# Filler matmuls in the recurrence: also beside the last three steps of odd blocks, and four instead of eight in each block's last step

## The chip, the cores and the metric

The kernel runs on the 8 cores of one Trainium2 chip. Every core runs the same program; the time is the device time of the slowest core, in microseconds (us). A core has five engines that work side by side and meet through semaphores: TensorE (PE; PEld is its weight load), VectorE (DVE), ScalarE (ACT), GpSimd (POOL) and SyncE (SP, which issues DMAs). TensorE's granted clock has two levels in this trace, shown as 1.00 (2.4 GHz) and 0.50 (1.2 GHz).

## What is computed

A two-layer decoder on 16 sequences of 128 tokens with 128 channels. The change lies in one of its six parts, a recurrence over the 128 tokens of each sequence:

```
def step(W, x_t):                        # W: [16, 128, 128], x_t: [16, 128]
    pre = jnp.einsum('boi,bi->bo', W, x_t)
    y_t = jax.nn.sigmoid(pre)
    dW = jnp.einsum('bo,bi->boi', y_t, x_t) - (y_t ** 2)[..., None] * W
    return W + lr * dW, y_t              # lr = 1/128
_, m_traj = lax.scan(step, W_init, jnp.swapaxes(X, 0, 1))
x = _layernorm(x + jnp.swapaxes(m_traj, 0, 1))
```

Before it stands an attention with 16 heads and a layer norm, behind it a gated feed-forward, two more attentions and a mixture of experts.

## The kernel before

Each core computes the first attention and the recurrence for all 16 sequences (its own two first), and what follows for its own two. The recurrence never forms W. It works on Gram products of the tokens, in 16 blocks (`NBLK`) of 8 steps (`C`), 128 tokens in all; in a tile of 128 partitions by 16 columns each step treats all sequences at once. Blocks are counted from 0; `k` is the block, `j = k % 2`, so that `j == 0` is an even block.

Inside a block each step is a chain of two engines. ScalarE takes the sigmoid (L927, tile `rec_YC`), VectorE makes the next step's argument with a scan (L1001, `rec_PN`), ScalarE takes the sigmoid of that, and so on. Beside it ScalarE squares the sigmoid (L932) and copies it (L933), and VectorE decays the later rows of the block and the coefficients `CF` (L993) and adds the products with the block's own Gram values (L1013, L1025, L1029).

At the end of a block the last decay of `CF` (it counts `fin_ready`) releases TensorE: a transpose of the coefficients (L836), ScalarE's copy of it (L922, `cTk`), and the products with the near Gram values, first for two steps (L840) and then for the other six (L841). VectorE adds them to the far part: L981 gives the first step's argument, L982 and L985 the rest. With L981 the next block starts.

TensorE has more work inside a block, none of which the steps of that block wait for. In an even block it transposes `U` (L846), waits for ScalarE's copy of that after step 1 (L938, `ut_kept`), accumulates a product into `rp` (L855), makes two Gram products for later blocks (L810), and then runs fillers beside steps 4 to 7. In an odd block it adds the start values into `rp` (L817, L818), from block 3 on then 16 products of kept rows with Gram values (L881, each issued as two matmuls, with the transpose L846 behind the second), waits for `ut_kept` and accumulates L885. Odd blocks from 1 to 13 have no fillers. Block 15 has nothing but fillers, beside all 8 steps. `rp` is read by the next blocks.

A filler is a product of a zero bf16 tile with itself (`still`), 128 columns wide, that nobody reads (L139, `keep_clock`). It is written to `np1`, the bank that L841 uses at the block's end. `beside_steps` waits for the sigmoid of a step and issues eight of them. TensorE executes its matmuls in the order of the program, so what is behind a filler waits until it has been issued.

Of the kernel before, what the change touches and what calls it, by code (L numbers as in the profile page):

```python
# [16 lines left out]
B, S, D = 16, 128, 128  # L17
# [21 lines left out]
C = 8  # L39
# [14 lines left out]
def need(eng, sem, value):  # L54

    if value <= 0:
        return
    eng.wait_ge(sem, value)

def decoder_program(nc, a, out):
    with ExitStack() as ctx:
# [74 lines left out]
        def keep_clock(bank_ap, times, columns=4 * P):  # L137
            for _ in range(times):
                nc.tensor.matmul(bank_ap, still[:, 0:P], still[:, 0:columns], start=True, stop=True)  # L139
# [395 lines left out]
        def recurrence(XTt, YT, more_loads):  # L535
# [23 lines left out]
            with ExitStack() as scope:  # L559
# [20 lines left out]
                with ExitStack() as inner:  # L580
# [10 lines left out]
                    @block.sync  # L591
                    def _(sp):
                        sp.dma_start(same[:], a["same"]).then_inc(c_loaded, 16)
                        for dst, name in more_loads:
                            sp.dma_start(dst[:], a[name]).then_inc(moe_landed, 16)
                        sp.wait_ge(c_loaded, 16)

                        sp.wait_ge(far_gram_kept, quads)
                        for k in range(1, NBLK):
                            sp.dma_start(gstore[k], GF[C * k:C * k + C, C * k:C * k + C, :]).then_inc(g_stored[k > GFIRST], 16)  # L600
# [121 lines left out]
                def lps(what, shape):  # L722
                    return scope.enter_context(nc.psum_tensor(f"rec_{what}", shape, F32))
# [15 lines left out]
                np1, utp = lps("np1", [P, D]), lps("utp", [P, D])  # L739
# [7 lines left out]
                def blocks(eng, slot):  # L747
                    for k in range(NBLK):
                        slot(k, k % 2)
# [54 lines left out]
                @block.tensor  # L804
                def _(pe):
                    def grams(k, j):
                        need(pe, gram_kept, k - 1)
                        if k == 1:
                            pe.wait_ge(gb_kept, 1)
                        nc.tensor.matmul(gp[j][:, 0:3 - j, :], XTt[:, C * k:C * k + C, :].rearrange("p t b -> p (t b)"),  # L810
                                         XTt[:, C * k + C:C * k + (4 - j) * C, :], start=True, stop=True).then_inc(gram_ready, 1)

                    pe.wait_ge(prod_ready, 1)
                    nc.tensor.matmul(gbp, lrs[:], prod[:], start=True, stop=True).then_inc(gb_ready, 1)

                    def w0x(t):
                        nc.tensor.matmul(rp[:], identR[:], W0X[0][:, :, t], start=True, stop=False, skip_group_check=True)  # L817
                        return nc.tensor.matmul(rp[:], identR[:], W0X[1][:, :, t], start=False, stop=False, skip_group_check=True)  # L818

                    w0x(slice(0, 2 * C)).then_inc(rpb_ready, 1)  # L820
                    grams(0, 0)

                    def beside_steps(k, steps):
                        for s in steps:

                            pe.wait_ge(y_ready, C * k + s + 1)
                            keep_clock(np1[:], 8, D)

                    def slot(k, j):
                        first_pair = k < 2  # L830
                        after_a_block = not (first_pair and k == 0)
                        if after_a_block:

                            pe.wait_ge(fin_ready, C * k)
                            pe.wait_ge(cy_ready, C * k)
                            nc.tensor.transpose(ctp, coefs(1 - j, slice(1, 1 + C)).rearrange("p s b -> p (s b)"),  # L836
                                                ident[:]).then_inc(ct_ready, 1)
                            pe.wait_ge(masked_ready, k)
                            pe.wait_ge(ct_kept, k)
                            nc.tensor.matmul(np0, cTk[:, 1 - j, :], gm[1 - j][:, 0, 0:2 * B], start=True, stop=True).then_inc(near_ready, 1)  # L840
                            nc.tensor.matmul(np_rest, cTk[:, 1 - j, :], gm[1 - j][:, 0, 2 * B:], start=True, stop=True).then_inc(near_ready, 1)  # L841
                        def transpose_u():

                            pe.wait_ge(u_ready, k)
                            need(pe, ut_kept, k - 1)
                            nc.tensor.transpose(utp[:], U[:].rearrange("p s b -> p (s b)"), ident[:]).then_inc(ut_ready, 1)  # L846

                        if j == 0:
                            if after_a_block:
                                transpose_u()  # L850
                            if after_a_block:

                                pe.wait_ge(t0_ready, k)
                                pe.wait_ge(ut_kept, k)
                                nc.tensor.matmul(rp[:, :, C:2 * C], uTk[:, 1, :], gm[1][:, 1, :].rearrange("p (t b) -> p b t", b=B),  # L855
                                                 start=False, stop=True, skip_group_check=True).then_inc(rpb_ready, 1)
                            grams(k + 1, 1)
                            if k < NBLK - 2:
                                grams(k + 2, 0)
                            if after_a_block:  # L860

                                pe.wait_ge(rest_ready, RESTS * k + 1)
                                beside_steps(k, range(4, C))
                            return
                        if k == NBLK - 1:

                            pe.wait_ge(rest_ready, RESTS * k + 1)
                            beside_steps(k, range(0, C))
                            return
                        if first_pair:  # L870
                            transpose_u()

                        pe.wait_ge(t0_ready, k)
                        ins = w0x(bass.ds(C * k + C, 2 * C))
                        if not first_pair:
                            for half_ in ut_landed:
                                pe.wait_ge(half_, 8 * (k - 1))
                            for b in range(B):
                                if b == 2:
                                    transpose_u()  # L880
                                ins = nc.tensor.matmul(rp[:, b, :], UT[:, b, :], GF[:, C * k + C:C * k + 3 * C, b],  # L881
                                                       start=False, stop=False, skip_group_check=True)
                        ins.then_inc(far_ready, 1)
                        pe.wait_ge(ut_kept, k)
                        nc.tensor.matmul(rp[:], uTk[:, 0, :], gm[0][:, 1:3, :].rearrange("p h (t b) -> p b (h t)", b=B),  # L885
                                         start=False, stop=True, skip_group_check=True).then_inc(rp_ready, 1)

                    blocks(pe, slot)

                @block.scalar  # L890
# [925 lines left out]
```

## Time and profile before

| | us |
|---|---|
| median of 3 runs | 549.72 (549.67 to 549.86) |
| the profiled execution | 548.99 |
| its span, slowest core (core 5) | 547.2 |
| spans of all cores | 542.0 to 547.2 |
| busy on core 5: PE, DVE, ACT, POOL | 458.0, 405.5, 384.6, 136.9 |

The span is the time from the first to the last instruction of a core; around it lie 1.8 us of the execution. Matmuls are pipelined and their ends are modelled in the profile, so that a row with several of them gives their spacing better by the start of what follows than by its own end. Times in the rows are us from the start of the span; ns are marked in the column heads.

### The profile page before, as it was taken

How to read it: one execution, taken by the hardware profiler on the slowest of the kernel's cores; microseconds unless marked ns; L12 is line 12 of the kernel's file. 1: busy time of each engine (PE TensorE's matmuls, PEld its weight loads, DVE VectorE, ACT ScalarE, POOL GpSimd, SP SyncE). 2: the span in 40 equal slices, each digit the busy share in tenths (PEclk: the TensorE clock that was granted, in tenths of full speed). 3: DMA queues.
4: the chain of work that ended last, by engine and by line, in shares of the span. 5: the costliest groups of instructions: out<-in, count | busy, mean ns of one | idle time of the engine just before them, and what ended most of it. 6: DMA issues, size and time to landing. Idle time of an engine off the chain costs nothing. (4 is left out here: it accounts for less than half of the span.)

```text
span 547.2 us, 10207 instructions; the slowest of 8 cores (542.0 to 547.2 us)
## 1 busy us (share of the span) xinstructions
PE 458.0 (84%) x2459; PEld 354.7 (65%) x2459; DVE 405.5 (74%) x2014; ACT 384.6 (70%) x1392; POOL 136.9 (25%) x164
## 2 busy tenths in 40 slices
PE   5999999999999999874556878678688189898995
PEld 2787888888888888654335666567463146465894
DVE  1699888999898989654587878788777866262765
ACT  2699999999999999750566666666645538382762
POOL 0235334443433323341111011111103760000000
PEclk8899999999999999987657765777579669897899
DMA  8870000000000000052311122122000000000000
GB/s 163 219 238 1 1 1 2 1 2 0 2 0 2 0 2 1 1 176 83 116 41 54 47 86 88 44 87 84 2 2 0 0 1 1 0 2 1 0 2 10
DMA packets 9123, 21.42 MB, mean 39 GB/s; under 512 B 2508, under 2 KB 5384, under 8 KB 8296
## 3 DMA queue, kind: packets, MB, share of 16 engines
q1 hardware_dynamic: 8984, 20.25, 12.6%
q10 hardware_dynamic: 80, 0.52, 0.4%
q8 instruction: 20, 0.33, 0.3%
q14 instruction: 39, 0.32, 0.2%
HBM read 19.79 MB, written 0.19 MB: 37 GB/s over the span
## 5 line engine op out<-in xcount | busy, mean ns | idle before, releaser
L394 ACT ACTIVATE a_P<-a_E,a_least 128x128 f32<-128x128 f32 x256 | 99.9, 395 | 0.0
L241 POOL TENSOR_TENSOR a_P<-a_P,a_rl 128x512 f32<-128x512 f32 x64 | 66.6, 1040 | 122.2 <-DVE a_rl L485 122.2
L492 DVE CUSTOM_DVE_ANT_0 a_E<-a_sp,causal 128x128 f32<-128x128 f32 x256 | 57.9, 281 | 0.5 <-PE a_sp L146 0.5
L927 ACT ACTIVATE rec_YC<-rec_PN 128x32 f32<-128x32 f32 x128 | 29.8, 233 | 38.9 <-DVE rec_PN L1001 27.7
L444 DVE TENSOR_TENSOR a_ZL<-a_zp,a_ZH 128x512 fp32r<-128x512 f32 x57 | 39.4, 692 | 18.3 <-ACT a_ZH L380 16.4
L394 ACT ACTIVATION_READ_ACCUMULATOR a_P<-a_E,a_least 128x1 f32 x256 | 49.0, 191 | 0.0
L511 DVE TENSOR_TENSOR a_PTL<-a_tp,a_PTH 128x512 fp32r<-128x512 f32 x64 | 43.5, 680 | 3.2 <-ACT a_PTH L420 3.0
L523 DVE TENSOR_TENSOR a_OL<-a_op,a_OH 128x512 fp32r<-128x512 f32 x64 | 43.5, 680 | 1.0 <-ACT a_OH L426 1.0
L426 ACT CAST a_OH<-a_op 128x512 fp32r<-128x512 f32 x64 | 37.8, 590 | 6.0 <-PE a_op L146 3.1
L329 PE MATMUL a_tp<-ident,a_P 128*128 128x128 f32 x256 | 38.5, 272 | 0.7 <-POOL a_P L241 0.7
L420 ACT CAST a_PTH<-a_tp 128x512 fp32r<-128x512 f32 x64 | 37.8, 591 | 0.3 <-PE a_tp L329 0.3
L329 PEld LDWEIGHTS a_tp<-ident,a_P 128*128 128x128 f32 x256 | 31.7, 141 | 9.2 <-POOL a_P L241 1.5
L380 ACT CAST a_ZH<-a_zp 128x512 fp32r<-128x512 f32 x57 | 33.4, 586 | 2.2 <-PE a_zp L146 2.1
L993 DVE SCALAR_TENSOR_TENSOR rec_CF<-rec_sq,rec_CF 128x16 f32<-128x16 f32 (+7 forms) x128 | 29.0, 226 | 7.3 <-ACT rec_sq L932 7.1
L1001 DVE TENSOR_TENSOR_SCAN rec_PN<-rec_YC,rec_W 128x64 f32<-128x64 f32 x112 | 31.3, 280 | 2.2 <-ACT rec_YC L927 2.2
L932 ACT ACTIVATE rec_sq<-rec_YC 128x16 f32<-128x16 f32 x128 | 29.5, 230 | 4.2
L772 POOL TENSOR_TENSOR rec_U<-rec_CF,rec_RA 128x128 f32<-128x128 f32 x14 | 6.4, 458 | 103.4 <-DVE rec_RA L977 103.4
L139 PEld LDWEIGHTS rec_np<-still 128*128 128x128 bf16 x288 | 25.5, 130 | 8.9 <-issue 4.4
L144 PE MATMUL a_op<-a_PTH,a_XSH 128*128 128x512 f32 x64 | 30.8, 481 | 0.3 <-DVE a_PTL L511 0.2
L1125 POOL TENSOR_TENSOR rstd<-rstd,half 128x4 f32<-128x4 f32 (+1 forms) x8 | 7.1, 890 | 88.9 <-DVE rstd L1581 64.1
L139 PE MATMUL rec_np<-still 128*128 128x128 bf16 x288 | 27.5, 277 | 1.8 <-ACT rec_YC L927 1.2
L144 PE MATMUL a_sp<-a_ZH,a_XH 128*128 128x512 f32 x64 | 25.4, 397 | 0.7 <-DVE a_ZL L444 0.7
(331 smaller groups left out, 1351.0 us busy)
## 6 DMA issues: line engine op xcount, KB each, us to landing
rec_GW<-gstore SPq DMA_DIRECT2D x15, 512.0 KB, 4.3
DWT<-in_dwT SPq DMA_DIRECT2D x1, 1664.0 KB, 9.1
GP<-in_gpT SPq DMA_DIRECT2D x1, 1664.0 KB, 10.6
UP<-in_upT SPq DMA_DIRECT2D x1, 1664.0 KB, 14.1
CTXT<-in_ctxT SPq DMA_DIRECT2D x1, 1024.0 KB, 7.4
XT<-in_xT SPq DMA_DIRECT2D x1, 768.0 KB, 10.1
rec_UT<-rec_uTk SPq DMA_DIRECT2D x12, 64.0 KB
CTXT<-in_wk ACTq DMA_DIRECT2D x1, 512.0 KB, 6.0
```

The costliest lines, as they stand in the source:

```text
L139: nc.tensor.matmul(bank_ap, still[:, 0:P], still[:, 0:columns], start=True, stop=True)
L144: nc.tensor.matmul(out_ap, lh, rh, start=start, stop=False)
L241: nc.gpsimd.tensor_tensor(Pb[:, n % 3], Pb[:, n % 3], rl[:, n % 2, :].unsqueeze(2).to_broadcast([P, HU, S]), ALU.mult).then_inc(pn_ready, 1)
L329: ins = nc.tensor.transpose(tp[n % 2][:, h, :], Pb[:, n % 3, h, :], ident[:])
L380: nc.scalar.copy(ZH[:, m // 4 % 2, m % 4], z_bank(m)[:]).then_inc(zh_ready, 1)
L394: ins = nc.scalar.activation(Pb[:, n % 3, h, :], Eb[:, n % 2, h, :], ACT.Exp, scale=-1.0, bias=least[:, n % 2, h:h + 1], accum_out=total[: ...
L420: nc.scalar.copy(PTH[:, n % 2], tp[n % 2][:]).then_inc(pth_ready, 1)
L426: nc.scalar.copy(OH[:, n // 4 % 2, :, n % 4, :], op[n % 2][:]).then_inc(oh_ready, 1)
L444: nc.vector.tensor_tensor(ZL[:, m // 4 % 2, m % 4], z_bank(m)[:], ZH[:, m // 4 % 2, m % 4].bitcast(F32), ALU.subtract).then_inc(zl_ready, 1)
L492: ins = nc.vector.tensor_tensor_reduce(Eb[:, n % 2, h, :], sp[n % 2][:, h, :], nmask[:], 1.0, MOST, ALU.add, ALU.min, accum_out=least[:, n ...
L511: nc.vector.tensor_tensor(PTL[:, n % 2], tp[n % 2][:], PTH[:, n % 2].bitcast(F32), ALU.subtract).then_inc(ptl_ready, 1)
L523: nc.vector.tensor_tensor(OL[:, n // 4 % 2, :, n % 4, :], op[n % 2][:], OH[:, n // 4 % 2, :, n % 4, :].bitcast(F32), ALU.subtract).then_in ...
```

## The change

Two places of TensorE's program change. In the last step of a block (`s == C - 1`) `beside_steps` issues 4 fillers in place of 8: this holds for the even blocks 2 to 14 and for block 15. And odd blocks 1 to 13, which had none, get fillers beside steps 5, 6 and 7 (8, 8 and 4), issued behind L885. In all there are 396 fillers in place of 288. No other engine's program changes.

```
                             pe.wait_ge(y_ready, C * k + s + 1)
-                            keep_clock(np1[:], 8, D)
+                            keep_clock(np1[:], 4 if s == C - 1 else 8, D)
...
                         pe.wait_ge(ut_kept, k)
                         nc.tensor.matmul(rp[:], uTk[:, 0, :], gm[0][:, 1:3, :].rearrange("p h (t b) -> p b (h t)", b=B),
                                          start=False, stop=True, skip_group_check=True).then_inc(rp_ready, 1)
+                        beside_steps(k, range(5, C))
```

## Rows read from the trace of the kernel before

**Rows 1.** Spans of the cores, and the mean granted TensorE clock.
```profile
core 2: 546.7 us, clock 0.860
...
core 5: 547.2 us, clock 0.859
```

**Rows 2.** The page's costliest groups: busy, mean ns of one, idle before, releaser.
```profile
L927 ACT ACTIVATE rec_YC<-rec_PN 128x32 f32<-128x32 f32 x128 | 29.8, 233 | 38.9 <-DVE rec_PN L1001 27.7
```

**Rows 3.** Timeline of core 5, end of block 3: start, us, engine line [idle before].
```profile
297.45 0.29 DVE L993 SCALAR_TENSOR_TENSOR rec_CF<-rec_sq,rec_CF 128x128 f32<-128x128 f32 x1 [0.44 <-ACT rec_sq L932]
...
297.80 0.47 PE L836 MATMUL rec_ctp<-ident,rec_CF 128*128 128x128 f32 x1 [2.29 <-DVE rec_CF L993]
...
299.43 0.19 DVE L981 TENSOR_TENSOR rec_PN<-rec_ctp,rec_t 128x16 f32<-128x16 f32 x1 [1.21 <-PE rec_ctp L840]
...
300.38 0.23 ACT L927 ACTIVATE rec_YC<-rec_PN 128x32 f32<-128x32 f32 x1
```

**Rows 4.** Timeline of core 5, end of block 4 and start of block 5.
```profile
306.37 0.45 PEld L139 LDWEIGHTS rec_np<-still 128*128 128x128 bf16 x8 [0.34 <-ACT rec_YC L927]
...
306.66 0.29 DVE L993 SCALAR_TENSOR_TENSOR rec_CF<-rec_sq,rec_CF 128x128 f32<-128x128 f32 x1 [0.44 <-ACT rec_sq L932]
...
307.01 0.33 PE L836 MATMUL rec_ctp<-ident,rec_CF 128*128 128x128 f32 x1
...
308.28 0.19 DVE L981 TENSOR_TENSOR rec_PN<-rec_ctp,rec_t 128x16 f32<-128x16 f32 x1 [0.84 <-PE rec_ctp L840]
...
308.55 0.51 PE L881 MATMUL rec_rp<-rec_GF,rec_UT 128*128 128x16 f32 x4
...
309.09 0.23 ACT L927 ACTIVATE rec_YC<-rec_PN 128x32 f32<-128x32 f32 x1
```

**Rows 5.** Timeline of core 5, end of block 6.
```profile
321.61 3.34 PEld L139 LDWEIGHTS rec_np<-still 128*128 128x128 bf16 x31 [0.20 <-issue]
...
324.06 0.29 DVE L993 SCALAR_TENSOR_TENSOR rec_CF<-rec_sq,rec_CF 128x128 f32<-128x128 f32 x1 [0.45 <-ACT rec_sq L932]
...
324.92 0.14 PEld L836 LDWEIGHTS rec_ctp<-ident,rec_CF 128*128 128x128 f32 x1
```

**Rows 6.** Timeline of core 5, end of block 8.
```profile
341.91 0.29 DVE L993 SCALAR_TENSOR_TENSOR rec_CF<-rec_sq,rec_CF 128x128 f32<-128x128 f32 x1 [0.45 <-ACT rec_sq L932]
...
342.42 0.14 PEld L836 LDWEIGHTS rec_ctp<-ident,rec_CF 128*128 128x128 f32 x1
```

**Rows 7.** Timeline of core 5, TensorE in the odd blocks 3, 5 and 7.
```profile
291.19 3.27 PE L881 MATMUL rec_rp<-rec_GF,rec_UT 128*128 128x16 f32 x28
...
294.30 1.20 PE L885 MATMUL rec_rp<-rec_gm,rec_uTk 128*128 128x256 f32 x2
...
312.89 1.20 PE L885 MATMUL rec_rp<-rec_gm,rec_uTk 128*128 128x256 f32 x2
315.43 0.48 PE L836 MATMUL rec_ctp<-ident,rec_CF 128*128 128x128 f32 x1 [1.33 <-DVE rec_CF L993]
...
330.29 1.44 PE L881 MATMUL rec_rp<-rec_GF,rec_UT 128*128 128x16 f32 x6
...
331.56 1.20 PE L885 MATMUL rec_rp<-rec_gm,rec_uTk 128*128 128x256 f32 x2
...
333.33 0.48 PE L836 MATMUL rec_ctp<-ident,rec_CF 128*128 128x128 f32 x1 [0.57 <-DVE rec_CF L993]
```

**Rows 8.** Windows of core 5: length, PE, PEld, DVE, ACT, POOL busy, PEclk, DMA, GB/s.
```profile
290.50:294.10 3.60, 3.60 (x35) 3.60 (x34) 3.35 (x25) 2.46 (x13) 0.30 (x1) 1.00 0.02 5
294.20:297.70 3.50, 1.31 (x4) 0.58 (x3) 3.02 (x22) 2.52 (x13) 0.00 (x0) 0.50 0.39 101
...
301.30:304.40 3.10, 3.10 (x10) 2.08 (x11) 3.10 (x26) 1.95 (x10) 0.00 (x0) 0.50 0.43 129
304.50:307.00 2.50, 1.99 (x30) 1.48 (x27) 1.80 (x12) 1.71 (x10) 0.00 (x0) 1.00 0.22 69
...
398.00:403.30 5.30, 5.30 (x51) 5.25 (x51) 5.27 (x41) 3.42 (x18) 0.00 (x0) 0.50 0.00 0
```

More of the change, by code:

```diff
@@ L826, in beside_steps @@
                             pe.wait_ge(y_ready, C * k + s + 1)
-                            keep_clock(np1[:], 8, D)
+                            keep_clock(np1[:], 4 if s == C - 1 else 8, D)
                     def slot(k, j):
@@ L886, in slot @@
                                          start=False, stop=True, skip_group_check=True).then_inc(rp_ready, 1)
+                        beside_steps(k, range(5, C))
                     blocks(pe, slot)
```

## The prediction

> **What bounds the kernel now.** First the spans of the cores: the time is that of the slowest core, core 5 with 547.2 us, and core 2 is only 0.5 us behind it [rows 1]. Next the page's costliest groups. The change lies in the recurrence alone, some 140 us of the span, and there the clock of the work is a chain of two engines: VectorE's scan (L1001), ScalarE's sigmoid (L927), scan again, 8 times a block; the sigmoid's own idle time ends with the scan [rows 2]. TensorE sets nothing inside a block. It comes onto the path once per block, at its end: the last decay (L993) releases the transpose (L836), its copy, the near products, and these release L981, the first step of the next block.
>
> So the next view is the timeline of two block ends. At the end of odd block 3 the clock is at its lower level: the decay ends at 297.74, L981 starts at 299.43, which is 1.69 us, and the second sigmoid starts 0.95 us after L981 [rows 3]. At the end of even block 4 it is at the upper level: 306.95 to 308.28, 1.33 us, and the second sigmoid comes 0.81 us after [rows 4]. One block end at the upper level instead of the lower is therefore worth 0.36 + 0.14 = 0.50 us. The seven ends of odd blocks 1 to 13 on core 5 are all like the first of these, so there is at most 7 x 0.50 = 3.5 us to win.
>
> **What the change adds: 140 fillers behind the last product of an odd block.** Seven odd blocks (1 to 13) get 8 + 8 + 4 = 20. In order on TensorE they stand behind the accumulation L885 and in front of the next transpose L836. One takes 0.45/8 = 0.056 us at the upper level [rows 4] and 3.34/31 = 0.108 us at the lower [rows 5]: 20 take 1.1 or 2.15 us. Where L885 is done before the sigmoid of step 5, they run in their steps, the last four end about 0.5 us after that step's sigmoid and the decay about 0.65 us after it, so they cost nothing; the cover is the last step's own decay. Block 3 is such a case: its L885 starts at 294.30, 3.4 us before the decay's end [rows 7, 3].
>
> Where L885 comes late, all 20 run in one piece and the transpose waits for them. L885 is late when the clock falls during the 32 products with the kept rows (L881). At the upper level they follow each other every (294.30 - 291.19)/28 = 0.111 us, at the lower every (331.56 - 330.29)/6 = 0.21 us [rows 7]. With L885 at 331.56, its two parts 0.75 us (an estimate from its 1.20 us, whose end is pipelined) and 2.15 us of fillers, TensorE is free at 334.46, where the transpose now starts at 333.33: +1.1 us. For block 5 the same sum is 312.89 + 2.9 = 315.79 against 315.43: +0.35 [rows 7]. The other five odd blocks of core 5 are early: 0. Were the clock history unchanged, the additions would cost this core **+1.45 us**.
>
> **What the change takes away: four fillers in step 7 of the seven even blocks and of block 15**, 32 in all. They matter only where the queue of fillers reaches past the decay. After block 6, 31 of them run back to back at the lower level and the transpose's weights load at 324.92 where the decay ended at 324.35: 0.57 us late [rows 5]. After block 8 it is 342.42 against 342.20, 0.22 us [rows 6], and the end of block 14 repeats that with 0.25 us; the other four ends are not late (0.06 us, as in [rows 4]). Four fillers at 0.108 us are 0.43 us, so the gain is 0.43 + 0.22 + 0.25 = **-0.9 us**. Those at the upper level, and those of block 15, lie beside the step's ScalarE and VectorE work and give nothing.
>
> **What moves: the clock.** The windows show when it rises and falls. It was 0.50 while TensorE worked on L855, grams and fillers without a pause from 301.3 to 304.4, and 1.00 from there; but from 398.0 to 403.3 it stayed at 0.50 under 5.3 us of unbroken work before it rose [rows 8]. It fell at 294.2 after 3.6 us of L881 in which TensorE counts as fully busy [rows 8]. So L881 does not hold it up. The new tail of an odd block, L885 and 20 fillers, is 0.75 + 2.15 = 2.9 us of dense work, close to the 3.1 us of the first stretch and well short of the second: it will have the clock up at some odd ends, not at all. I take three of seven, as the tail lies between a stretch that was enough and one that was not: **-1.5 us** (bounds 0 and -3.5).
>
> **Rule and row.** TensorE counts as fully busy from 290.5 to 294.1, and the granted clock is down from 294.2 [rows 8]. The Trainium skill, "TensorE: Matmul & The Clock Gate", section "Why this matters for your kernels", says that one keeps the full clock by leaving no long idle gap between bursts of matmuls. By that rule the new tails close the gap that is left in odd blocks, every odd end is at the upper level, and the change is a plain gain: 545.3, as in rival 1. By the row it is not, and the sum below stands. The trace shows no clock that stays up because the engine counts as busy.
>
> **The price of the same feedback.** Today the clock rises near the end of each even block and what it then gives is spent on the block end and on L881. A clock raised in the odd tail falls again in the even block, whose transpose and near products leave gaps, and the shorter even tail (28 fillers for 32) has to raise it anew. If it comes up earlier, it also falls earlier, and the next odd block has its 32 L881 at the lower level. The bounds for such a block, counted from L981: L881 starts 0.27 us after it [rows 4]; wholly low, 0.27 + 32 x 0.21 + 0.2 for the transpose between them = 7.2 us, L885 to 7.95, fillers to 10.1, where the transpose would start at 7.3 (315.43 less 308.28 in block 5 [rows 4, 7], plus the 0.14 of a low start): +2.8 us. Half low, after a high start: 0.27 + 16 x 0.111 + 16 x 0.21 + 0.2 = 5.6, L885 to 6.35, fillers to 8.5, against 7.15: +1.35. I take the middle, 2.1 us, and two such blocks among the 56 odd blocks that have fillers on whichever of the eight cores ends last: **+4.2 us** (bounds 0 and, for four wholly low ones, 11.2). Two is a choice: today the clock falls within L881 in two of the six odd blocks of core 5 that have it and at its end or just behind it in the other four, so a small shift decides, and of eight cores the worst one counts.
>
> Nothing waits for the fillers by a semaphore; each odd block gains three waits on a sigmoid already needed by the chain. What is queued behind them is only the next block's transpose, and that is the price above. No DMA is issued or moved.
>
> **Sum.** -0.9 + 1.45 - 1.5 + 4.2 = +3.25 us. The profiled execution took 548.99 us (span 547.2 and 1.8 around it), so 552.2; the median shown is 549.72, 0.73 higher, and with it the forecast is **553.0 us**.
>
> **Rivals.**
>
> 1. *The clock is held* (faster). The odd tail raises the clock, the even tail has it before it is spent, and L881 always begins high. Then all seven odd ends win 0.50, no L885 is late, 20 fillers take 1.1 us beside the steps: 549.72 - 3.5 - 0.9 = 545.3; with four of seven and one late L885, 548. For it: the tail of 2.9 us is nearly as long as the 3.1 us after which the clock rose. Against: the clock fell at the end of a stretch of L881. It decides from the point where no core has an odd block that begins low. 0.16.
>
> 2. *No feedback* (same). The clock's history stays as it is: -0.9 + 1.45, less one odd end, 549.8. For it: on core 5 five odd blocks have an early L885. Against: 2.9 us of new dense work cannot leave it untouched. That the change does nothing is in this case too. 0.14.
>
> 3. *The loss repeats* (slower still). One core falls into a pattern in which each odd block begins low: four blocks at 2.8 less 0.9 is +10.3, so 560. For it: a late transpose shifts the next blocks too, so the state can repeat. Against: behind L855 and the grams, an even tail of 28 fillers is still a longer dense stretch than the one that was enough in [rows 8]. 0.20.
>
> The forecast itself (one to three low blocks on the slowest core) gets 0.50; its own range is 549.72 - 0.95 + 2.1 = 550.9 for one to 555.1 for three.
>
> **How the numbers follow.** Faster by over 0.2% (1.1 us, about what this kernel's measurement can tell from no change) is rival 1: 0.16. Within it is rival 2: 0.14. Slower are the forecast and rival 3: 0.70. The range 548.0 to 558.5 leaves out the better part of rival 1 and the worse half of rival 3, some 0.2 together.
>
> **What would show it.** Right: in odd blocks, on some core, L139 stands directly in front of L836 and the transpose starts 1 to 3 us after the decay, with L881 spaced 0.21 us from the block's start; at even ends the transpose never waits over 0.2 us; some odd ends take 1.33 us. Wrong: every L836 within 0.1 us of its decay on all cores (rival 1 or 2, told apart by the clock at the odd ends), or the delay at even ends instead. The weakest step is the count of low blocks; the prices stand on rows.

## The result and the profile after

| kernel | median of runs, us | lowest to highest |
|---|---|---|
| before | 549.34 (9 runs) | 547.89 to 549.86 |
| changed | 556.15 (9 runs) | 552.43 to 558.30 |

The ratio is 1.012 with a 95% interval of 1.0098 to 1.0142: 6.8 us slower, where the forecast was 553.0 us. The profiled execution took 554.94 us. It and one other run are left out of the ratio, because cores 0 to 3 (or 4 to 7) came out longer as a group; late block ends, spread unevenly over the cores, are enough for that here, as the rows below show.

The spans of the changed kernel, beside [rows 1]:

```profile
core 0: 542.0 us, clock 0.882
core 1: 549.0 us, clock 0.862
core 2: 553.2 us, clock 0.854
core 3: 553.0 us, clock 0.856
core 4: 541.8 us, clock 0.882
core 5: 539.9 us, clock 0.897
core 6: 544.6 us, clock 0.880
core 7: 551.3 us, clock 0.856
```

One program has taken two courses. Cores 0, 4 and 5 end at 539.9 to 542.0 us, no later than the earliest core before the change (542.0 of 542.0 to 547.2), core 6 at 544.6; cores 1, 2, 3 and 7 end at 549.0 to 553.2. Which cores are the long ones changes from run to run, but none of the nine runs is without: 29 of their 72 cores have a mean clock under 0.87, as the four long cores above have, from one to four in each run. The time is that of the slowest core.

On core 2, the slowest, this is the timeline from the end of block 4 to that of block 5; the lines behind L885 have moved by one (L994 is the decay that was L993, L982 the first step that was L981). It answers to [rows 4] and [rows 7].

```profile
303.59 0.29 DVE L994 SCALAR_TENSOR_TENSOR rec_CF<-rec_sq,rec_CF 128x128 f32<-128x128 f32 x1 [0.44 <-ACT rec_sq L933]
...
303.93 0.33 PE L836 MATMUL rec_ctp<-ident,rec_CF 128*128 128x128 f32 x1 [0.25 <-DVE rec_CF L994]
...
305.20 0.19 DVE L982 TENSOR_TENSOR rec_PN<-rec_ctp,rec_t 128x16 f32<-128x16 f32 x1 [0.83 <-PE rec_ctp L840]
...
305.47 0.51 PE L881 MATMUL rec_rp<-rec_GF,rec_UT 128*128 128x16 f32 x4
...
307.81 4.21 PE L881 MATMUL rec_rp<-rec_GF,rec_UT 128*128 128x16 f32 x19
...
311.87 1.20 PE L885 MATMUL rec_rp<-rec_gm,rec_uTk 128*128 128x256 f32 x2
...
312.01 0.29 DVE L994 SCALAR_TENSOR_TENSOR rec_CF<-rec_sq,rec_CF 128x128 f32<-128x128 f32 x1 [0.44 <-ACT rec_sq L933]
...
312.88 2.32 PE L139 MATMUL rec_np<-still 128*128 128x128 bf16 x20
...
314.99 0.42 PE L836 MATMUL rec_ctp<-ident,rec_CF 128*128 128x128 f32 x1
...
316.48 0.19 DVE L982 TENSOR_TENSOR rec_PN<-rec_ctp,rec_t 128x16 f32<-128x16 f32 x1 [2.85 <-PE rec_ctp L840]
```

The last decay of block 5 ends at 312.30. The transpose starts at 314.99, since twenty fillers stand in front of it: they come 0.105 us apart (2.11 us from the first to the transpose) behind an L885 that started only 0.43 us before that decay ended. L885 is late because the last 19 of the L881 came (311.87 - 307.81)/19 = 0.214 us apart. A transpose on time starts 0.05 to 0.06 us after the decay (here 303.93 against 303.88), so this end is 2.64 us late. The six ends of blocks 3 to 13 on this core are late by 1.08, 2.64, 1.98, 0.86, 2.01 and 1.20 us, 9.8 us together; on cores 1, 3 and 7 the late ends give 7.1, 6.1 and 6.7 us, and on each of these cores four of them are over 0.5 us late. Before the change no odd end is late on any core.

The same stretch on core 0, which took the other course:

```profile
303.56 0.33 PE L836 MATMUL rec_ctp<-ident,rec_CF 128*128 128x128 f32 x1 [0.25 <-DVE rec_CF L994]
...
305.59 3.31 PE L881 MATMUL rec_rp<-rec_GF,rec_UT 128*128 128x16 f32 x28
...
308.74 1.20 PE L885 MATMUL rec_rp<-rec_gm,rec_uTk 128*128 128x256 f32 x2
...
309.75 2.32 PE L139 MATMUL rec_np<-still 128*128 128x128 bf16 x20
...
311.63 0.29 DVE L994 SCALAR_TENSOR_TENSOR rec_CF<-rec_sq,rec_CF 128x128 f32<-128x128 f32 x1 [0.44 <-ACT rec_sq L933]
...
311.98 0.33 PE L836 MATMUL rec_ctp<-ident,rec_CF 128*128 128x128 f32 x1
...
313.24 0.19 DVE L982 TENSOR_TENSOR rec_PN<-rec_ctp,rec_t 128x16 f32<-128x16 f32 x1 [0.83 <-PE rec_ctp L840]
```

Here L881 is 0.112 us apart, L885 starts 3.2 us before the decay's end, the fillers run beside the steps, the transpose is on time, and from the decay's end (311.92) to L982 it takes 1.32 us where the odd ends of before took 1.69 [rows 3].

The granted clock goes with it. Windows of core 2 from the end of block 4 on, columns as in [rows 8]:

```profile
302.50:305.90 3.40, 2.54 (x24) 2.03 (x25) 2.08 (x12) 2.35 (x12) 1.15 (x2) 1.00 0.02 5
305.90:309.30 3.40, 3.40 (x18) 3.40 (x18) 3.40 (x27) 2.34 (x14) 0.00 (x0) 0.50 0.00 0
309.30:312.30 3.00, 3.00 (x14) 3.00 (x15) 2.53 (x18) 2.20 (x12) 0.00 (x0) 0.50 0.00 0
```

The same of core 0:

```profile
301.70:305.10 3.40, 2.50 (x26) 1.82 (x25) 2.06 (x13) 2.22 (x11) 1.04 (x2) 1.00 0.31 98
305.10:308.50 3.40, 3.40 (x34) 3.40 (x33) 3.39 (x24) 2.37 (x13) 0.11 (x1) 1.00 0.00 0
```

On core 0 the clock stays at its upper level over the even end and all of L881. On core 2 it is lost at 305.9, 0.4 us after L881 began, and it stays at 0.50 although TensorE counts as busy for every one of the next 6.4 us.

Even ends of core 2, after block 6 and after block 8, which answer to [rows 5] and [rows 6]:

```profile
323.33 0.29 DVE L994 SCALAR_TENSOR_TENSOR rec_CF<-rec_sq,rec_CF 128x128 f32<-128x128 f32 x1 [0.44 <-ACT rec_sq L933]
...
323.67 0.33 PE L836 MATMUL rec_ctp<-ident,rec_CF 128*128 128x128 f32 x1 [0.24 <-DVE rec_CF L994]
...
342.61 0.29 DVE L994 SCALAR_TENSOR_TENSOR rec_CF<-rec_sq,rec_CF 128x128 f32<-128x128 f32 x1 [0.44 <-ACT rec_sq L933]
...
343.19 0.40 PE L836 MATMUL rec_ctp<-ident,rec_CF 128*128 128x128 f32 x1
```

The first is on time, the second 0.23 us late. All even ends of this core together are late by 0.68 us, where they were late by 1.29 us on the same core before.

Last, the recurrence (from its first argument to its last decay) and all that follows it, on core 2 after the change:

```profile
257.87:408.40 150.53, 121.97 (x755) 100.96 (x754) 113.11 (x766) 92.22 (x462) 18.92 (x29) 0.65 0.21 59
408.40:553.20 144.80, 116.25 (x607) 80.02 (x607) 85.75 (x405) 75.67 (x198) 27.54 (x31) 0.85 0.01 2
```

and before it:

```profile
260.82:403.75 142.93, 105.79 (x647) 82.69 (x646) 113.01 (x766) 92.33 (x462) 18.94 (x29) 0.64 0.21 62
403.75:546.70 142.95, 112.85 (x608) 77.94 (x607) 85.68 (x404) 75.43 (x198) 27.53 (x31) 0.90 0.01 2
```

The recurrence grew by 7.6 us: 9.8 of late odd ends, less 0.6 at the even ends, less three odd ends raised by 0.50, which gives 7.7. The stages behind it grew by 1.85 us without any edit in them; their granted clock fell from 0.90 to 0.85. The recurrence began 2.95 us earlier, which is within what the cores of one run differ by (255.9 to 261.8 before) and is not the change's. The sum, 7.6 + 1.85 - 2.95 = 6.5, is the 546.7 to 553.2 of this core.

### The profile page after: what moved, and what is told of

Its sections match the earlier page's. It is cut to its first block and busy times, and to the rows that moved or that the text cites. A ratio compares the mean times of both kernels' runs of the same rounds, so it can differ in the third digit from the quotient of the medians.

```text
span 553.2 us, 10423 instructions; the slowest of 8 cores (539.9 to 553.2 us)
## 1 busy us (share of the span) xinstructions
PE 477.2 (86%) x2567; PEld 374.2 (68%) x2567; DVE 406.1 (73%) x2014; ACT 385.0 (70%) x1392; POOL 137.1 (25%) x164
## 5 line engine op out<-in xcount | busy, mean ns | idle before, releaser
L139 PEld LDWEIGHTS rec_np<-still 128*128 128x128 bf16 x396 | 38.1, 138 | 17.2 <-ACT rec_YC L928 6.2
L139 PE MATMUL rec_np<-still 128*128 128x128 bf16 x396 | 42.6, 294 | 6.1 <-ACT rec_YC L928 5.6
L994 DVE SCALAR_TENSOR_TENSOR rec_CF<-rec_sq,rec_CF 128x16 f32<-128x16 f32 (+7 forms) x128 | 29.2, 228 | 7.3 <-ACT rec_sq L933 7.1
L881 PEld LDWEIGHTS rec_rp<-rec_GF,rec_UT 128*128 128x128 f32 x192 | 34.1, 277 | 0.0
L881 PE MATMUL rec_rp<-rec_GF,rec_UT 128*128 128x16 f32 x192 | 34.0, 325 | 0.0
```

## The experiments

The explanations that were tested are called theories in the expectations; A to C stood before the first run, D and E came after runs 1 to 4. They are: A, the queue: with the tails in place, a late L885 puts twenty fillers in front of the transpose; B, the halving in the even blocks loses by itself; C, the clock falls for another reason than the 16-column products L881; D, the two edits together: with odd tails, the upper clock that has to last through L881 is the one that the even tail brings, and four fillers fewer shorten it; E, block 15 and the later stages. Every run was timed against the kernel before on the same chip, and the ratios are to that. From here on a late end is one whose transpose starts over 0.5 us later than on time, and an odd end is counted at the upper level when it takes under 1.5 us without its delay.

**1. The halving alone.** No call behind L885.

```
-                            keep_clock(np1[:], 8, D)
+                            keep_clock(np1[:], 4 if s == C - 1 else 8, D)
```

> Only the halving in step 7 (even blocks and block 15), no fillers in odd blocks. Theory A (the loss is the 20 fillers that stand between a late L885 and the transpose L836): the loss is gone; no transpose at an odd end has L139 directly in front of it, the delays at even ends fall from up to 0.6 us to below 0.2, the time is 0.9 us under to 1.5 us over that of before (the shorter even tail may raise the clock later, so that an odd block begins low now and then). Rival B (the loss is the shorter even tail, after which odd blocks begin at the lower clock): most of the loss stays, 4 us or more over before.

Measured: 549.87 us, ratio 1.0009 (0.9997 to 1.0020). B falls. The recurrence is 141.4 to 142.2 us long on every core, where it was 141.7 to 143.0, with no late odd end; the even ends' delay has gone from 0.7 to 1.4 us down to 0.1 to 0.4. The stages behind it take 144.3 us on seven of the cores, against 142.9 on five of them before, and give the microsecond back. The clock of this kernel comes up again with runs 9 to 11.

**2. The odd tails alone.** Behind L885 8, 8 and 4 as in the change, everywhere else 8.

```
+                            keep_clock(np1[:], 4 if s == C - 1 and k % 2 and k < NBLK - 1 else 8, D)
...
+                        beside_steps(k, range(5, C))
```

> Only the odd tails (8, 8 and 4 fillers), the even blocks and block 15 with 8 in step 7 as before. Theory A: the loss stays, 3 to 8 us over before, with transposes 1 to 3 us behind the decay at odd ends, and delays at even ends as before (0.2 to 0.6 us). Rival B (the halving does it): within 1 us of before.

Measured: 546.72 us, ratio 0.9953 (0.9934 to 0.9972): faster than either kernel. A alone had expected the loss to stay, and missed: the tails, which carry all the late ends in the changed kernel, gain when the even blocks keep their 8. No core has more than one late odd end, 47 of the 56 odd ends are at the upper clock, and the recurrence takes 138.9 to 141.9 us. Core 2 at the end of block 4 and through the next L881:

```profile
301.60:305.00 3.40, 2.72 (x31) 2.04 (x28) 2.06 (x13) 2.30 (x11) 1.12 (x2) 1.00 0.04 12
305.00:308.30 3.30, 3.30 (x33) 3.30 (x31) 3.29 (x24) 2.29 (x13) 0.03 (x1) 1.00 0.00 0
```

**3. and 4. L881 made wide.** Each of the products with kept rows gets 128 columns in place of 16, zeros for the other seven sequences, so that the sums are the same; GpSimd copies the Gram values into the wide tile, between the zeros, once per odd block. Run with the change and with the kernel before.

```
-                                ins = nc.tensor.matmul(rp[:, b, :], UT[:, b, :], GF[:, C * k + C:C * k + 3 * C, b],
+                                first_col = half_cols * (b // 8)
+                                zeros = half_cols * (b + 1) - 2 * C - 2 * C * (b % 8)
+                                ins = nc.tensor.matmul(flat[:, first_col:first_col + half_cols], UT[:, b, :], GZ[:, zeros:zeros + half_cols],
```

> The changed kernel, but each product L881 is 128 columns wide in place of 16: its moving operand is a copy of the same Gram values with zeros for the seven other sequences of its half, so that nothing but zeros is added to their columns; GpSimd makes the copy a block ahead. Spacing expected unchanged (0.111 us at the upper level, 0.21 at the lower), as other 128-column products of the same type show it. Theory A with its cause (L881 does not hold the clock, because 16 columns are little work): the clock stays up through L881 in most blocks, L885 comes early, the odd tails fit into their steps, and the transpose is within 0.1 us of the decay at most odd ends: 2 to 4 us under before. Rival C (the clock falls for another reason than L881's narrow products): as the changed kernel, 5 us or more over before.

> The kernel before with L881 widened in the same way, no other edit. Theory A: the clock stays up longer in odd blocks, so that some odd ends are at the upper level (1.33 us in place of 1.69) and no L885 is late: 0.5 to 2.5 us under before. Rival C: no change, within 0.5 us of before.

Measured: 548.82 us, ratio 1.0000 (0.9988 to 1.0013), with the change; 548.92, 1.0008 (0.9996 to 1.0020), without. With nothing else altered but GpSimd's copy the loss of the changed kernel is gone, and with it every odd end that was over 0.5 us late (19 of 56 before the widening, none after). This is core 2 of the changed kernel with wide products, end of block 4 and L881 of block 5 again:

```profile
302.50:305.90 3.40, 2.36 (x20) 1.86 (x21) 2.06 (x12) 2.31 (x12) 1.14 (x2) 0.92 0.04 7
305.90:309.30 3.40, 3.40 (x20) 3.40 (x20) 3.40 (x26) 2.38 (x13) 0.00 (x0) 0.58 0.00 0
309.30:312.30 3.00, 3.00 (x28) 2.46 (x27) 2.52 (x19) 2.17 (x13) 0.00 (x0) 1.00 0.00 0
```

Even here the clock is lost before 305.9, where the first L881 starts; but it is back before 309.3, in the middle of L881, where in the changed kernel it stayed at 0.50 through all the rest of the narrow products. In run 4 the wide products keep the clock: from the first L881 to L885 it takes 3.68 us in all six blocks of six cores (the other two are told at the end), where the kernel before took over 3.7 us, up to 5.4, in 23 of 48. So C falls. Run 3 was expected 2 to 4 us under the kernel before and is not; what takes its gain is told with run 12, on a kernel without the halving.

**5. and 6. The halving split.** Odd tails in both; the halving in the even blocks 2 to 14 only, and in block 15 only.

```
+                            keep_clock(np1[:], 4 if s == C - 1 and k < NBLK - 1 else 8, D)
...
+                            keep_clock(np1[:], 4 if s == C - 1 and k % 2 else 8, D)
```

> The changed kernel, but block 15 keeps 8 fillers in step 7; even blocks 2 to 14 have 4 there, odd tails 8, 8 and 4. Theory D (the two edits harm each other: with odd tails the high clock that is to carry the next L881 must come from the even tail, and four fewer fillers there shorten it to half, so that L881 goes low and the 20 fillers of that odd block stand in front of its transpose): the loss stays, 4 to 7 us over before, with transposes 1 to 3 us late at odd ends. Rival E (the loss is block 15's: the clock at the end of the recurrence and what the last stages take): within 2 us of the kernel with odd tails alone, some 2 us under before.

> Odd tails of 8, 8 and 4, even blocks with 8 in step 7 as before, block 15 with 4. Theory D: no odd block goes low, the recurrence takes some 137 to 139 us as with odd tails alone; the time is 1 to 3 us under before, at most 1.5 us over that of odd tails alone for the last stages. Rival E: 5 us or more over before.

Measured: 555.80 us, ratio 1.0097 (1.0060 to 1.0133), and 546.60, 0.9961 (0.9946 to 0.9975). E falls; the loss is in the even blocks. Run 5 has 18 late odd ends over its eight cores, run 6 has 4.

**7. Eight everywhere.** The tails with 8, 8 and 8, and no halving.

```
                             keep_clock(np1[:], 8, D)
...
+                        beside_steps(k, range(5, C))
```

> Odd tails of 8, 8 and 8, everything else as before (8 everywhere). Theory D: as odd tails of 8, 8 and 4, some 2.5 us under before: at the upper level four more fillers take 0.22 us and the last step's decay hides them; where an odd end is low they cost up to 0.4 us there. If the number in the tail alone decided, it would lose as the changed kernel does.

Measured: 548.28 us, ratio 0.9995 (0.9982 to 1.0009). The clock is held as in run 2 (50 odd ends at the upper level), but four more fillers in the odd blocks' last step reach past the decay: on the cores with no end over 0.5 us late, the odd ends still add up to 1.1 to 1.6 us, and two cores reach 3.0 with one or two late ones. The recurrence of these cores is 139.2 to 140.8 us, where cores without a late end took 138.9 to 139.0 in run 2, and the stages behind it take 142.6 to 142.9 us where run 2 has 141.7 to 141.9 on seven cores. So the last four fillers of the odd tail cost a little, and it is the halving in the even blocks that loses; how far the fall from run 2's ratio is theirs, and how far that of the later stages, is not separated.

**8. The odd tails alone, with wide products.**

> Odd tails of 8, 8 and 4, 8 in every other place, and L881 widened to 128 columns with zeros. Theory D: the clock now stands on three legs (tail, tail, L881); no L881 goes low on any core, odd ends are at the upper level nearly everywhere, the recurrence takes 137 to 138.5 us on all cores; in all 2 to 4 us under before, unless the last stages take back 1.4 us, as they did with the widened kernels so far. Against it: as with the widened changed kernel, within 1 us of before.

Measured: 550.10 us, ratio 1.0008 (0.9991 to 1.0024). No odd end is late on any core and L881 takes 3.68 us in all 48 places, but the gain of run 2 is gone. What took it is told with run 12.

**9. to 11. How much, and where.** Odd tails and 8 in block 15 in all three. Run 9: 6 fillers in the even blocks' last step. Run 10: 12 beside step 6 and 4 beside step 7 of the even blocks. Run 11: even blocks halved as in the change, the odd tails thinned to 4, 4 and 4.

```
+                            keep_clock(np1[:], 8 if s < C - 1 or k == NBLK - 1 else 4 if k % 2 else 6, D)
...
+                            keep_clock(np1[:], 8 if s < C - 2 or k == NBLK - 1 else 4 if s == C - 1 else 8 if k % 2 else 12, D)
...
+                            keep_clock(np1[:], 8 if k == NBLK - 1 else 4 if s == C - 1 or k % 2 else 8, D)
```

> Odd tails 8, 8, 4 as in the change; the last step of the even blocks has 6 fillers, between the 8 that gained (0.9953) and the 4 that lost (1.012); block 15 keeps 8. Theory D (the stretch at the upper clock that the even end starts must last through the next block's narrow products; fewer fillers shorten it) expects a time between the two, 547 to 555, by the share of cores and blocks in which these products fall to the lower clock: on the slowest core one to four odd ends more than 0.5 us late. A rival, that any halving costs the same as soon as the tails are there, expects four to six late ends and 554 to 556.

> Odd tails 8, 8, 4; in the even blocks 12 fillers beside step 6 and 4 beside step 7, so that they have as many fillers as in the kernel before, only four of them a step earlier; block 15 keeps 8. If what counts is how much TensorE does ahead of the even end, the loss goes: about 547, ratio 0.995 to 0.998, no more than one late odd end on a core. If what counts is the work of the last step itself, right in front of the transpose (theory D as it was put for the even end), it stays: 553 to 557, four to six late odd ends on the slowest cores.

> Even blocks 2 to 14 halved as in the change, but the odd tails have 4, 4 and 4 fillers in place of 8, 8 and 4; block 15 keeps 8. Theory D with the price of a late end as the number of fillers between the late L885 and the transpose expects the late ends to stay and each to shrink by up to eight fillers, 0.4 us at the spacing of the upper clock and 0.9 us at that of the lower: from 1.0 to 2.7 us each to under 1.8, and 549 to 553. If the fillers in front of the transpose are not what makes the late ends, their length stays, and so does 555.

Measured: run 9 547.82 us, 0.9988 (0.9974 to 1.0001); run 10 545.57, 0.9953 (0.9935 to 0.9970), as good as run 2; run 11 549.81, 1.0016 (1.0005 to 1.0026).

Run 10 corrects D. The even end has the same four fillers in front of its transpose as in the change, and there is no loss: what counts is how many fillers the even tail has in all, 32 against 28, not whether the last four stand in the last step. Run 9 shows how sharp that is: with 30, where a mixture was expected, no core has more than one late odd end. Its recurrence (138.7 to 140.6 us) is as short as in run 2, and what it lacks against run 2 is in the later stages, 144.3 us on all cores where run 2 has 141.7 to 142.7.

The time from the first L881 to L885 shows it best. It is 3.55 us when L881 is wholly at the upper clock. In blocks 3, 5, 7, 9, 11 and 13:

| core | 3 | 5 | 7 | 9 | 11 | 13 |
|---|---|---|---|---|---|---|
| changed kernel, core 1 | 5.16 | 6.55 | 5.92 | 5.10 | 3.55 | 3.55 |
| changed kernel, core 2 | 5.07 | 6.40 | 5.74 | 4.92 | 5.87 | 5.06 |
| changed kernel, core 6 | 5.17 | 3.55 | 3.55 | 3.55 | 3.56 | 3.55 |
| run 2, core 2 | 5.36 | 3.68 | 3.56 | 3.55 | 3.56 | 3.55 |
| run 9, core 1 | 5.14 | 3.55 | 3.55 | 3.55 | 3.55 | 3.55 |

Such a slow block, over 4.9 us, is found in every kernel with full odd tails and narrow products, most often as block 3. In runs 2, 6, 9 and 10, with an even tail of 30 or 32 fillers, there are 16 of them, and each time the next odd block is back at 3.55 to 3.72 us. In the changed kernel, with 28, four cores have a slow block 3; on core 6 the next is back, on cores 1, 2 and 7 it is slower still, 6.20 to 6.55. The halving does this without the tails too: in run 1, where no odd end is late, six cores go from 5.06 to 5.18 us in block 3 to 5.77 to 5.90 in block 5 and are back at 3.55 in block 7, where six cores of the kernel before go from 5.23 to 5.40 straight back to 3.55. So it is not the late end alone that makes the next block slow; that late ends keep such a row going, up to six blocks on core 2, is argued from this and not shown by a run of its own. Counted over the even ends 4 to 12 of all cores, the upper clock doesn't last 4 us beyond the last decay in 15 of 40 cases in the changed kernel and 15 in run 5, in 12 in run 1 and 6 in the kernel before, and in 1, 1, 2, 0 and 0 in runs 2, 6, 7, 9 and 10. What decides between core 6 and core 1, with 5.17 and 5.16 us in block 3, stays open.

Run 11 prices the queue. The clock is lost nearly as often (14 of 40 even ends), yet the delays at the odd ends add up to no more than 0.3 to 1.0 us on seven cores and 2.3 on core 5, whose block 5 shows the sum: 28 products, most of them at the lower clock (0.195 us apart in the mean), then twelve fillers in place of twenty.

```profile
306.09 5.63 PE L881 MATMUL rec_rp<-rec_GF,rec_UT 128*128 128x16 f32 x28
...
311.56 1.20 PE L885 MATMUL rec_rp<-rec_gm,rec_uTk 128*128 128x256 f32 x2
...
312.12 0.29 DVE L994 SCALAR_TENSOR_TENSOR rec_CF<-rec_sq,rec_CF 128x128 f32<-128x128 f32 x1 [0.45 <-ACT rec_sq L933]
...
312.57 1.47 PE L139 MATMUL rec_np<-still 128*128 128x128 bf16 x12
...
313.83 0.42 PE L836 MATMUL rec_ctp<-ident,rec_CF 128*128 128x128 f32 x1
```

The twelve take 1.26 us, 0.105 each, and the transpose is 1.36 us late. But a thin tail no longer raises the odd ends either: none of 56 is at the upper clock.

**12. The wide copy on ScalarE.** As run 8, with the copy into the wide tile taken from GpSimd and put behind ScalarE's two copies at the start of an even block.

```
+                            if j == 0 and k < NBLK - 2:
+                                place_grams(k + 1)
...
-                        nc.gpsimd.tensor_copy(at, GF[:, C * k + C:C * k + 3 * C, :].rearrange("p t b -> p b t")).then_inc(gz_ready, 1)
+                        nc.scalar.copy(at, GF[:, C * k + C:C * k + 3 * C, :].rearrange("p t b -> p b t")).then_inc(gz_ready, 1)
```

> As the kernel with odd tails alone and the widened products of kept rows, but ScalarE in place of GpSimd copies the Gram values into the wide tile, at the start of each even block from 2 to 12 behind the two copies that stand there, where it is idle for 0.53 us at the upper clock (estimate of the copy: 0.36 us, between its 0.26 us for 128 and its 0.47 us for 384 values a row). If GpSimd's copy is what made these blocks 0.4 us longer, they go back to 7.1 to 7.4 us, the recurrence loses some 2 us against that kernel, and no odd end is late: 546 to 548, at or below the odd tails alone. If the copy delays the first sigmoid instead, each of six even blocks starts up to 0.4 us later and the time stays at 549 to 551.

Measured: 547.87 us, ratio 0.9970 (0.9959 to 0.9980). The two timelines at the start of block 4 on core 0, run 8 first:

```profile
295.93 0.62 POOL L775 COPY rec_GZ<-rec_GF 128x256 f32<-128x256 f32 x1
...
296.02 0.71 DVE L1033 TENSOR_TENSOR rec_gt<-rec_GW,rec_YC 128x96 f32<-128x96 f32 x1
```

and run 12:

```profile
295.35 0.65 ACT L920 COPY rec_GZ<-rec_GF 128x256 f32<-128x256 f32 x1
...
295.76 0.19 DVE L1001 TENSOR_TENSOR rec_PN<-rec_ctp,rec_t 128x16 f32<-128x16 f32 x1 [0.83 <-PE rec_ctp L845]
...
296.45 0.30 DVE L1033 TENSOR_TENSOR rec_gt<-rec_GW,rec_YC 128x96 f32<-128x96 f32 x1
```

The same VectorE product takes 0.71 us beside GpSimd's copy and 0.30 us without it: 0.41 us, which is what the even blocks 4 to 12 were longer by in run 8 (7.5 to 7.8 us from the first argument to the last decay, for 7.1 to 7.4), some 2 us in all. With the copy on ScalarE, which took 0.65 us and not the 0.36 expected but delays no sigmoid, the recurrence is 139.0 us on six of the eight cores and no odd end is late anywhere. The rest of the difference to run 8 stands in the stages behind it, which take 143.0 to 146.1 us in run 8 and 141.7 to 142.0 on five cores of run 12. Why run 12 is not below run 2 is not shown. By the Trainium skill, "SBUF — State Buffer", section "SBUF: two separate sides", VectorE and GpSimd share one pair of ports, and nothing else inside the engines' side contends. The rows agree: the product is longer beside GpSimd's copy, and VectorE's L1001, which lies beside ScalarE's copy in run 12, takes 0.19 us there and 0.18 us in run 8, where ScalarE copies nothing at that time.

By their ratios runs 2 and 10 are the fastest, with run 6 within their intervals, and they beat both the kernel before and the changed one.

## Why the prediction was right, and where it was not

The direction, the place and the mechanism came out: the loss stands at the ends of odd blocks, with the fillers right in front of the transpose, behind an L885 that is late because L881 ran at the lower clock. The size did not: 3.25 us were forecast, 6.8 measured.

- *Block ends*: 0.36 us per raised odd end were read from [rows 3] and [rows 4]; core 0 shows 1.69 - 1.32 = 0.37. *Raised ends*: three of seven were taken, and core 2 has three. That agreement is luck: on the cores that kept the clock it is six, and 37 of 56 over all.
- *Price of a low block*: 2.1 us was the middle of 1.35 and 2.8. The six on core 2 lie between 0.86 and 2.64, mean 1.63. In the dearest, L881 took 6.40 us, between the sums for half low and wholly low; none was wholly low.
- *Number of low blocks*: this is the step that failed. "Two such blocks" on the slowest core was a choice; it has six, and cores 1, 3 and 7 have four each. The term, 1.45 + 4.2 = 5.65 us with the late ends of the old clock history, measured 9.8. What stands behind it is the repetition of rival 3: on cores 1, 2 and 7 a slow block is followed by a slower one. It was given 0.20 as a case of its own, with four blocks at 2.8.
- *Its cause*: the text named the even tail's 28 fillers in passing. Runs 1, 2 and 5 show that it is a condition: tails without the halving gain 0.5%, the halving without tails changes nothing, and the two together lose. The clock falls early nearly as often in run 1 (12 of 40 even ends) as in the changed kernel (15), but without the tails nothing stands behind a late L885 that delays the transpose. The forecast, which added up the parts one by one, had no term for the two together.
- *Even ends*: -0.9 us forecast, -0.6 on core 2. That the transpose there would never wait over 0.2 us missed slightly; after blocks 2, 8 and 12 it is 0.23 us late.
- *The later stages* stood at nothing in the sum, and took 1.85 us more on core 2, and the recurrence began 2.95 us earlier there. Neither was in the sum; that the second makes up for the first is luck.
- *Rival 1* came true on cores 0, 4 and 5, which have no late end and six raised ones, 138.8 to 139.0 us in the recurrence. It did not set the time, because the slowest core counts; in run 10 it holds on seven of eight cores, and there it does.
- *Rule and row*: core 2 is fully busy from 305.9 to 312.3 and its clock is down all that time, so a clock that stays up for want of idle gaps is not what this trace shows. By the rule of the Trainium skill, "TensorE: Matmul & The Clock Gate", section "Why this matters for your kernels", that leaving no long idle gap keeps it, the tails would have gained on every core; the trace disagrees, and it decides. In run 3, with products of 128 columns in place of 16, the clock is back in the middle of them.

## What to carry to other kernels

A filler is free only as long as nothing late stands ahead of it on its engine: twenty of them cost nothing on core 0 and 2.64 us on core 2, so their price is to be read at the latest arrival, not at the usual one. Where the clock depends on the work and the work's timing on the clock, the edits have to be tried alone and together, since two harmless ones can make a pattern that repeats; and with eight cores, the chance that one of them falls into it counts, not the mean. Narrow products whose spacing does not depend on their columns can be widened at little cost (L881 to L885 3.68 us for 3.55), if what fills the wider tile does not itself stand in the way.

## What the runs showed of the hardware

- Products of 128 rows with 16 or with 128 columns, each with its own weight load, follow each other at nearly the same spacing at the upper clock: it is 3.55 us from the first L881 to L885 in the narrow form and 3.68 us in the wide one.
- The stages behind the recurrence, untouched in every run, took 141.7, 142.9 or 144.3 us on most cores of the kernels with narrow products, with the mean granted clock higher in the shorter ones (0.91 on core 5 and 0.85 on core 2 of the changed kernel). A recurrence that ends a microsecond earlier can lose that again there, as in runs 1 and 9.
- ScalarE's copy of 128x256 values into a tile with gaps took 0.65 us, where copies of 128 and 384 values a row took 0.26 and 0.47 us.
